# A tail of top-1 experts: other places among the last layered passes, a mixed order behind them, and two waits at what the scratch needs

**Profiler page.** One profiled execution on the slowest core, in us unless ns is written; L12 is line 12 of the kernel. 1 busy time (PEld: TensorE's weight loads), 2 busy tenths in 40 slices (PEclk: granted clock), 3 DMA queues, 4 the chain that ended last, 5 costly groups with the idle time before them and its releaser, 6 DMA issues.

```text
span 2654.0 us, 43953 instructions
## 1 busy us (share of the span) xinstructions
PE 2418.2 (91%) x15747; PEld 1029.9 (39%) x15754; DVE 2017.3 (76%) x4111; ACT 1797.5 (68%) x3609; POOL 1080.3 (41%) x1342
## 2 busy tenths in 40 slices
PE   6999898999878899999999999999999999998776
PEld 3445454454612233333333333333333333333334
DVE  6778868878677788888888888888888888784323
ACT  4667657667335577777777777777777777777342
POOL 2544545445531344434444444434443334432211
PEclk9999999999868899999999999999999999999778
DMA  2000000000220122222222222212221212220000
GB/s 75 1 1 1 1 1 1 1 27 1 71 61 23 50 69 57 66 56 57 70 59 64 56 73 59 56 52 70 55 64 47 67 49 59 66 54 22 21 6 12
DMA packets 108562, 112.92 MB, mean 43 GB/s; under 512 B 15809, under 2 KB 96951, under 8 KB 107319
## 3 DMA queue, kind: packets, MB, share of 16 engines
q1 hardware_dynamic: 108345, 110.12, 15.1%
HBM read 14.80 MB, written 1.05 MB: 6 GB/s over the span
## 4 chain that ended last, share of the span: by engine, by line
PE 52%; DVE 24%; POOL 9%; issue 4%; ACT 4%; DMA 3%; SPq 2%; POOLq 0%; DVEq 0%; another core or an unknown queue 0%; ACTq 0%
DVE A L1609 9%; PE psum L1136 7%; PE psum L1119 5%; PE psum L1107 5%; PE psum L1042 4%; PE psum L1229 4%; PE psum L1236 3%; DVE A L1631 3%; PE psum L1017 3%; PE psum L1008 3%; DMA A<-A 3%; PE psum L932 3%; DVE nm L1477 2%; POOL A L2001 2%; PE psum L1201 2%
## 5 line engine op out<-in xcount | busy, mean ns | idle before, releaser
L1609 DVE TENSOR_REDUCE A<-psum 128x1 f32<-128x512 f32 x1536 | 994.8, 684 | 201.4 <-PE psum L1119 196.7
L1826 ACT ACTIVATE A<-psum 128x512 f32<-128x512 f32 x1536 | 820.5, 599 | 275.7 <-PE psum L1107 142.7
L1119 PE MATMUL psum<-A 64*128 64x512 bf16 x1536 | 486.7, 394 | 47.3 <-DVE A L1609 36.0
L1107 PE MATMUL psum<-A 64*128 64x512 bf16 x1536 | 417.7, 387 | 21.9 <-ACT A L1826 15.2
L1136 PE MATMUL psum<-A 128*9 128x512 f32 (+1 forms) x3072 | 405.7, 606 | 1.5 <-ACT A L1826 0.5
L1970 POOL TENSOR_TENSOR A<-A,rden 128x512 f32<-128x512 f32 x256 | 265.2, 1057 | 256.0 <-DVE rden L1494 256.0
L1119 PEld LDWEIGHTS psum<-A 64*128 64x128 bf16 x1536 | 125.0, 96 | 373.0 <-DVE A L1609 333.5
L1856 ACT ACTIVATE A<-psum 77x512 f32<-77x512 f32 x384 | 204.7, 595 | 36.1 <-PE psum L1191 34.0
L1767 ACT ACTIVATE A<-psum,nm 128x512 f32<-128x512 f32 x256 | 175.5, 686 | 75.4 <-DVE nm L1480 74.6
L2001 POOL TENSOR_TENSOR A<-A 128x512 f32<-128x512 f32 (+1 forms) x78 | 97.2, 1246 | 297.6 <-DMA A<-A 294.1
L1107 PEld LDWEIGHTS psum<-A 64*128 64x128 bf16 x1536 | 105.7, 94 | 251.7 <-ACT A L1826 103.3
(11 more groups left out here) (211 smaller groups left out, 3920.8 us busy)
## 6 DMA issues: line engine op xcount, KB each, us to landing
A<-A SPq DMA_DIRECT2D x456, 128.0 KB, 2.4
A<-A SPq DMA_DIRECT2D x336, 64.0 KB, 2.0
A<-zero SPq DMA_DIRECT2D x51, 128.0 KB, 2.3
wl<-in_wl SPq DMA_DIRECT2D x6, 1024.0 KB, 5.0
A<-A SPq DMA_DIRECT2D x36, 78.0 KB, 2.1
A<-in_nT SPq DMA_DIRECT2D x1, 1664.0 KB, 6.9
A<-in_w SPq DMA_DIRECT2D x2, 512.0 KB, 7.1
A<-in_w SPq DMA_DIRECT2D x1, 1024.0 KB, 6.0
```

Of the source, the lines that this page charges most:

```text
L1107: handle.matmul(bank(b), k_st[bt][lo:lo + ROW, h // 2, k * P:(k + 1) * P], q_st[m % 3][lo:lo + ROW, h // 2, :], start=True, stop=True).the ...
L1119: handle.matmul(bank(b), q_st[m % 3][lo:lo + ROW, pair, q * P:(q + 1) * P], k_st[bt][lo:lo + ROW, pair, :], start=True, stop=True).then_in ...
L1609: handle.tensor_reduce(nm[:, pair // 4, q, j, pair % 4:pair % 4 + 1], bank(3 + j), AX.X, ALU.max, negate=True).then_inc(mx, 1)
L1826: handle.activation(pT[:, block % 2, i % GROUP, :], bank(ring_of["scores", m, i]), ACT.Exp, scale=HD1 ** -0.5).then_inc(ex, 1)
```

**Starting point.**

| what | before |
|---|---|
| median of runs, us | 2654.75 |
| profiled execution: time, us | 2656.16 |
| profiled execution: span, us | 2654.0 |
| mean granted TensorE clock | 0.955 |
| TensorE busy, share of span | 91% |
| VectorE busy | 76% |
| ScalarE busy | 68% |
| GpSimd busy | 41% |

**Computes.**

```python
for i in range(NL):                       # 6 layers
    x = x + self_attention(adaln(x)) ; x = x + cross_attention(adaln(x), context)
    x = x + gelu(adaln(x) @ f1.T + f1b) @ f2.T + f2b
...
x_n = layernorm(x)                        # then the experts, on every token
logits = x_n @ gate_w.T ; sel = argmax(logits) ; rw = sigmoid(max(logits))
for e in range(8):
    xs = x_n * (rw * (sel == e))[:, None]
    out = out + (xs @ w_up[e].T) * silu(xs @ w_gate[e].T) @ w_down[e].T
x = x + out
```

**Change tried.** The tables give batches 0 and 1 other places, let some parts of batch 2 in among the passes, and list the rest under "last" in an order in which batches 2 and 3 are mixed. The helper yields that list in place of the batch-by-batch one. The sigmoids and products of VectorE wait for the scores of one step fewer; the copies of the second transposes wait for what the former waited for. The load of the experts' weights stands at another place of its queue.

```diff
         EXPERTS_TENSOR = {
...
-            ("f1", 0, 21): [("e_up", 0, 0)],
-            ("f2", 0, 21): [("e_up", 1, 0)],
-            ("scores", 63, 23): [("e_up", 2, 0)],
...
-            ("cross_max", 3, 23): [("e_up", 0, 1)],
-            ("cshift_turn", 0, 23): [("e_up", 1, 1)],
-            ("cross_scores", 2, 23): [("e_up", 2, 1)],
-            ("co_turn", 0, 23): [("e_up", 3, 1)],
-            ("cross_weigh", 2, 23): [("e_turn2", 0, 1)],
-            ("co_turn", 1, 23): [("e_turn2", 1, 1)],
-            ("catt_turn", 0, 23): [("e_turn2", 2, 1)],
-            ("co", 0, 23): [("e_turn2", 3, 1)],
-            ("f_turn", 0, 23): [("e_down", 0, 1), ("e_down", 1, 1)],
...
+            ("scores", 56, 23): [("e_up", 0, 0)],
+            ("scores", 59, 23): [("e_up", 1, 0)],
+            ("scores", 61, 23): [("e_up", 2, 0)],
...
+            ("cross_max", 2, 23): [("e_up", 0, 1)],
+            ("cross_max", 5, 23): [("e_up", 1, 1)],
+            ("cross_scores", 0, 23): [("e_up", 2, 1)],
+            ("cross_scores", 3, 23): [("e_up", 3, 1)],
+            ("catt_turn", 0, 23): [("e_turn2", 0, 1)],
+            ("f_turn", 0, 23): [("e_turn2", 1, 1), ("e_turn2", 2, 1), ("e_down", 0, 1), ("e_turn2", 3, 1), ("e_down", 1, 1), ("e_down",
+                2, 1)],
+            ("f1", 1, 23): [("e_down", 3, 1)],
+            "last": [("e_turn", 0, 2), ("e_logits", 0, 2), ("e_up", 0, 2), ("e_up", 1, 2), ("e_up", 2, 2), ("e_up", 3, 2), ("e_turn2",
+                0, 2), ("e_turn2", 1, 2), ("e_turn2", 2, 2), ("e_turn2", 3, 2), ("e_turn", 0, 3), ("e_down", 0, 2), ("e_down", 1, 2),
+                ("e_down", 2, 2), ("e_down", 3, 2), ("e_logits", 0, 3), ("e_up", 0, 3), ("e_up", 1, 3), ("e_up", 2, 3), ("e_turn2", 0,
+                3), ("e_up", 3, 3), ("e_turn2", 1, 3), ("e_down", 0, 3), ("e_turn2", 2, 3), ("e_down", 1, 3), ("e_turn2", 3, 3),
+                ("e_down", 2, 3), ("e_down", 3, 3)],
         }
         EXPERTS_SCALAR = {
...
-            ("cshift_out", 0, 23): [("e_turned", 0, 1), ("e_weight", 0, 1), ("e_sigmoid", 0, 1)],
-            ("cross_exp", 0, 23): [("e_sigmoid", 1, 1)],
-            ("cross_exp", 5, 23): [("e_sigmoid", 2, 1)],
-            ("cross_exp", 12, 23): [("e_sigmoid", 3, 1)],
...
+            ("cshift_out", 0, 23): [("e_weight", 0, 1), ("e_sigmoid", 0, 1), ("e_sigmoid", 1, 1)],
+            ("cross_exp", 0, 23): [("e_sigmoid", 2, 1)],
+            ("co_out", 1, 23): [("e_sigmoid", 3, 1)],
...
         EXPERTS_VECTOR = {
...
+            ("cross_max", 3, 23): [("e_mul", 0, 1)],
+            ("cdivide", 0, 23): [("e_mul", 1, 1), ("e_mul", 2, 1), ("e_stats", 0, 2)],
             ("cdivide", 1, 23): [("e_mul", 3, 1)],
-            ("x_f", 0, 23): [("e_sum", 0, 1)],
+            ("x_f", 0, 23): [("e_norm", 0, 2), ("e_sum", 0, 1)],
+            "last": [("e_top", 0, 2), ("e_pick", 0, 2), ("e_mul", 0, 2), ("e_mul", 1, 2), ("e_mul", 2, 2), ("e_stats", 0, 3), ("e_mul",
+                3, 2), ("e_norm", 0, 3), ("e_sum", 0, 2), ("e_top", 0, 3), ("e_pick", 0, 3), ("e_mul", 0, 3), ("e_mul", 1, 3), ("e_mul",
+                2, 3), ("e_mul", 3, 3), ("e_sum", 0, 3)],
         }
         EXPERTS_POOL = {
...
             ("f_norm", 0, 23): [("e_mul2", 0, 1), ("e_mul2", 1, 1), ("e_mul2", 2, 1), ("e_mul2", 3, 1)],
+            "last": [("e_power", 0, 2), ("e_mul2", 0, 2), ("e_mul2", 1, 2), ("e_mul2", 2, 2), ("e_mul2", 3, 2), ("e_power", 0, 3),
+                ("e_mul2", 0, 3), ("e_mul2", 1, 3), ("e_mul2", 2, 3), ("e_mul2", 3, 3)],
         }
         EXPERTS_SYNC = {
-            ("q_zero", 0, 23): [("experts", 0, 0)],
+            ("cshift_rows", 0, 20): [("experts", 0, 0)],
         }
...
-            for bt in range(B):
-                for name, i in all_guests[0 if bt == B - 1 else -1]:
-                    if (name, i, bt) not in seen:
-                        yield name, i, STEPS - B + bt
...
+            for name, i, bt in (guests or {}).get("last", ()):
+                yield name, i, STEPS - B + bt
...
                 if name == "e_mul":
...
-                    dve.wait_ge(sc_ps, 64 * DONE_ROWS)
+                    dve.wait_ge(sc_ps, 64 * (DONE_ROWS - 1))
...
                 if name == "e_sigmoid":
                     act.wait_ge(e_rw, bt + 1)
-                    act.wait_ge(sc_ps, 64 * DONE_ROWS)
+                    act.wait_ge(sc_ps, 64 * (DONE_ROWS - 1))
...
                 if name == "e_turned2":
                     act.wait_ge(e_hT, QT * bt + i + 1)
+                    act.wait_ge(sc_ps, 64 * DONE_ROWS)
```

More of the change, by code:

```diff
@@ L531, in build @@
         EXPERTS_TENSOR = {
-            ("scores", 40, 23): [("e_turn", 0, 0)],
-            ("cross_max", 0, 22): [("e_logits", 0, 0)],
-            ("f1", 0, 21): [("e_up", 0, 0)],
-            ("f2", 0, 21): [("e_up", 1, 0)],
-            ("scores", 63, 23): [("e_up", 2, 0)],
[L537 to L546, removed]
-            ("cross_max", 3, 23): [("e_up", 0, 1)],
-            ("cshift_turn", 0, 23): [("e_up", 1, 1)],
-            ("cross_scores", 2, 23): [("e_up", 2, 1)],
-            ("co_turn", 0, 23): [("e_up", 3, 1)],
@@ L551, in build @@
-            ("cross_weigh", 2, 23): [("e_turn2", 0, 1)],
-            ("co_turn", 1, 23): [("e_turn2", 1, 1)],
-            ("catt_turn", 0, 23): [("e_turn2", 2, 1)],
-            ("co", 0, 23): [("e_turn2", 3, 1)],
-            ("f_turn", 0, 23): [("e_down", 0, 1), ("e_down", 1, 1)],
-            ("f1", 0, 23): [("e_down", 2, 1)],
-            ("f1", 2, 23): [("e_down", 3, 1)],
+            ("co", 0, 21): [("e_turn", 0, 0)],
+            ("scores", 52, 23): [("e_logits", 0, 0)],
+            ("scores", 56, 23): [("e_up", 0, 0)],
@@ new lines, in build @@
+            ("scores", 59, 23): [("e_up", 1, 0)],
+            ("scores", 61, 23): [("e_up", 2, 0)],
+            ("cshift_turn", 0, 22): [("e_up", 3, 0)],
+            ("cross_scores", 0, 22): [("e_turn2", 0, 0), ("e_turn2", 1, 0)],
+            ("cross_scores", 3, 22): [("e_turn2", 2, 0)],
+            ("cross_scores", 14, 22): [("e_turn2", 3, 0)],
+            ("cross_weigh", 2, 22): [("e_turn", 0, 1)],
+            ("co", 0, 22): [("e_down", 0, 0)],
+            ("cross_max", 0, 23): [("e_down", 1, 0), ("e_down", 2, 0), ("e_logits", 0, 1), ("e_down", 3, 0)],
@@ L558, in build @@
         }
         EXPERTS_SCALAR = {
-            ("exp", 41, 23): [("e_turned", 0, 0)],
-            ("exp", 52, 23): [("e_weight", 0, 0)],
-            ("exp", 56, 23): [("e_sigmoid", 0, 0)],
+            ("exp", 50, 23): [("e_turned", 0, 0)],
+            ("exp", 56, 23): [("e_weight", 0, 0), ("e_sigmoid", 0, 0)],
             ("exp", 59, 23): [("e_sigmoid", 1, 0)],
@@ L573, in build @@
-            ("cross_exp", 12, 23): [("e_sigmoid", 3, 1)],
-            ("co_out", 1, 23): [("e_turned2", 0, 1)],
-            ("catt_out", 0, 23): [("e_turned2", 1, 1)],
-            ("f_mod", 0, 23): [("e_turned2", 2, 1), ("e_turned2", 3, 1)],
+            ("cross_exp", 0, 22): [("e_turned2", 0, 0)],
+            ("cross_exp", 11, 22): [("e_turned2", 1, 0)],
+            ("cross_exp", 15, 22): [("e_turned2", 2, 0)],
+            ("co_out", 1, 22): [("e_turned", 0, 1)],
+            ("f_mod", 0, 22): [("e_turned2", 3, 0)],
@@ new lines, in build @@
+            ("cshift_out", 0, 23): [("e_weight", 0, 1), ("e_sigmoid", 0, 1), ("e_sigmoid", 1, 1)],
+            ("cross_exp", 0, 23): [("e_sigmoid", 2, 1)],
+            ("co_out", 1, 23): [("e_sigmoid", 3, 1)],
+            ("f_mod", 0, 23): [("e_turned2", 0, 1), ("e_turned2", 1, 1), ("e_turned2", 2, 1), ("e_turned2", 3, 1)],
+            "last": [("e_turned", 0, 2), ("e_weight", 0, 2), ("e_sigmoid", 0, 2), ("e_sigmoid", 1, 2), ("e_sigmoid", 2, 2),
+                ("e_sigmoid", 3, 2), ("e_turned2", 0, 2), ("e_turned2", 1, 2), ("e_turned2", 2, 2), ("e_turned2", 3, 2), ("e_turned", 0,
+                3), ("e_weight", 0, 3), ("e_sigmoid", 0, 3), ("e_sigmoid", 1, 3), ("e_sigmoid", 2, 3), ("e_turned2", 0, 3),
+                ("e_sigmoid", 3, 3), ("e_turned2", 1, 3), ("e_turned2", 2, 3), ("e_turned2", 3, 3)],
@@ L577, in build @@
         }
         EXPERTS_VECTOR = {
-            ("cq_rope", 0, 22): [("e_stats", 0, 0)],
+            ("max", 55, 23): [("e_stats", 0, 0)],
             ("x_co", 0, 21): [("e_norm", 0, 0)],
-            ("cross_max", 1, 22): [("e_top", 0, 0), ("e_pick", 0, 0)],
-            ("x_f", 0, 21): [("e_mul", 0, 0)],
-            ("cross_max", 2, 22): [("e_mul", 1, 0)],
+            ("cross_max", 1, 22): [("e_top", 0, 0)],
+            ("x_f", 0, 21): [("e_pick", 0, 0), ("e_mul", 0, 0), ("e_mul", 1, 0)],
@@ L584, in build @@
             ("cross_max", 5, 22): [("e_mul", 2, 0)],
[L585 to L592, removed]
+            ("x_so", 0, 23): [("e_stats", 0, 1), ("e_mul", 3, 0), ("e_norm", 0, 1)],
@@ L593, in build @@
+            ("cross_max", 1, 23): [("e_top", 0, 1)],
+            ("x_f", 0, 22): [("e_pick", 0, 1), ("e_sum", 0, 0)],
+            ("cross_max", 3, 23): [("e_mul", 0, 1)],
```

(29 more changed lines are left out.)

**Estimate beforehand.** The prediction took dependences, not an engine, to bound the last 200 us, with batches 2 and 3 as private chains in sequence. 5.4 + 5.4 - 1.5 + 3 gave about 12 us saved: 2642.5 us, range 2633 to 2651.

**After the run.** Faster: a run takes 1.4% less time than it did.

| | before | after |
|---|---|---|
| median of the runs, us | 2655.94 | 2617.28 |
| lowest to highest, us | 2650.08 to 2659.04 | 2611.36 to 2622.51 |
| ratio after / before, 95% interval | | 0.9857 (0.9837 to 0.9877) |
| profiled execution: time / span, us | 2656.16 / 2654.0 | 2617.28 / 2615.1 |
| mean granted TensorE clock | 0.955 | 0.964 |

The account below looks back on a forecast made before the run.

Parts of the forecast that it names:

- Batch 2's statistics and norm ahead of the last residual add: After the last layered step: batch 2's transposes can start at about 2595.9 instead of 2601.27, saving 5.4 us.
- Batch 3's statistics and norm under batch 2's work: Behind the passes: batch 3's sum, statistics, power and norm go between batch 2's products, under its TensorE work, saving 5.4 us.
- the loss of some 1.5 us against it: TensorE waits for batch 3's norm, as GpSimd raises its variance only behind batch 2's four products; estimated at 1.5 us.
- The tail's total, 9.3 us: Behind the last layered step: two savings of 5.4 us each, for batches 2 and 3, less a 1.5 us wait.
- some 3 us: Late cross-attention: batch 1's sigmoids sit together, so two or three 1.28 us table loads among the cross exponentials go.
- The way to end slower: Last two steps: batch 1's products hold VectorE, its transposes delay the FFN; each over 15 us longer, about 2659 us; slower 0.07.

**Why the prediction was right on the direction and wrong on the size.**

The main cause of the measured outcome is the places of the experts of batches 0 and 1 among the last steps. An engine does its list in order, and before the change many of these parts stood ahead of parts that the layered chain was waiting for. Between step 21's cross-attention add and step 23's FFN add the change saves 32.2 us (173.7 to 141.5 us). With the new places alone, and the old order behind the passes, the kernel took 2628.49 us, ratio 0.9895 (0.986 to 0.9929); with only the new order behind the passes it took 2641.03 us, ratio 0.9932 (0.9906 to 0.9957). Of the 32.2 us, which the places alone bring about, 14.3 us are less idle time of TensorE and 18.0 us are less busy time with the same matmuls, at a mean granted clock of 0.84 in place of 0.75. What the order would give there at an unchanged clock, and what the clock gives back, no run separates.

In what follows the tail is the stretch from step 23's FFN add to the end.

- **Batch 2's statistics and norm ahead of the last residual add, 5.4 us: right.** Its transposes started 5.4 us after the start of that add and now start with it (2573.26 against 2573.29).
- **Batch 3's statistics and norm under batch 2's work, 5.4 us: right**, and so was the loss of some 1.5 us against it: TensorE now waits 1.2 us for batch 3's norm.
- **The tail's total, 9.3 us: too small; it saved 16.4 us (58.2 to 41.8).** The missing term is the clock, which was put at nothing. TensorE had stood idle for 5.46 and 5.44 us ahead of the two batches' first transposes, and the logits behind them took 1.87 us, where in the tail after they take 1.06 us or less. With matmuls that nothing uses put into these idle stretches of the old tail, the granted clock there went from about 0.8 to 1.00 and the tail from 58.2 to 52.1 us with no part moved: 6.1 us, where the forecast of the tail was 7.1 us short; the last 1 us stays open. The low clock, 0.83 and 0.81, stood in the rows that the prediction rested on, and its sum left the matmuls behind the idle stretches at the durations of that clock. The Trainium skill, "TensorE: Matmul & The Clock Gate", section "HAM oscillation", tells of a kernel whose waits for transfers bring each next burst of matmuls to the lower clock, and advises to restructure the loop so that TensorE stays at the higher one. The trace agrees, with 0.82 against 1.00 for the same tail, though the waits here were for the norm on VectorE and not for transfers.
- **The step that failed: "some 3 us" for what happens ahead of the tail.** The prediction counted only table loads that would vanish beside batch 1's sigmoids; 32.2 us were saved there. It read the chain's last 60 us and one table load, and never compared the late steps with an ordinary one: step 21 took 33.4 us from its cross-attention add to its FFN add where step 20 took 21.9 us, and that excess was there to be read; the change took 8.2 us of it away. With all of batch 1's parts put back, the stretch from step 22's cross-attention add to step 23's went from 58.0 to 73.6 us and the kernel to 2632.72 us, ratio 0.9918 (0.989 to 0.9947): 15.6 us for batch 1, of which the two vanished breaks of the exponentials, 2 x 3.3 us, are less than half. With batch 0's four up-projections alone put back ahead of step 21's f1 and f2, that step's FFN and the stretch behind it lost 6.4 us of the 16.2 us gained: TensorE waits 2.8 us for a product ahead of f2, and the up-projection and a part of f2 run at half clock. The other 10 us of batch 0's share were not taken apart; the traces show that one piece is a wait of TensorE for ScalarE, 2.90 us before and at most 0.30 us after, where the gate's sigmoid with its two table loads had stood amid the exponentials of the scores.
- **The way to end slower, batch 1's products and transposes holding up the last steps by over 15 us: at most a small part of it came.** From step 22's FFN add to step 23's next transposes (those of the shifts), the stretch with the cross maxima, among which batch 1's first product was moved up, it takes 14.4 us where it took 12.1 us. What follows, to step 23's cross-attention add, takes 24.6 us where it took 36.0.
- **What the prediction did not price: the weight load, some 5 us lost.** The load of 776 KB was moved to just ahead of a row copy on the same queue, and TensorE waited 3.11 us for that copy. With the load and the waits as before, the stretch from step 19's FFN add to step 21's self-attention add went from 31.5 back to 26.9 us, and with the stretch behind it from 121.2 to 115.6 us. The kernel took 2608.74 us, ratio 0.9813 (0.9785 to 0.9841), against 0.9857 (0.9837 to 0.9877) for the whole change; these intervals touch, so the stretches decide.
- **The two waits gave nothing**, as the same run shows: with them put back, every stretch behind step 21's cross-attention add stayed within 1 us. The sigmoids and products stand behind up-projections that TensorE issues after the scores in question.

**What to carry to other kernels.**

Where parts with slack are woven into in-order lists, put each one behind the part that the chain needs next and not ahead of it, and never ahead of one if it must first wait for another engine's answer. To price such a change, set the late stretches, landmark by landmark, against an undisturbed stretch of the same kind: the excess shows where better places can give something, but it is no bound: step 21's FFN, 11.5 us over an ordinary step, gave 8.2 us, and step 22's, 3.3 us over, gave 6.2 us. Where a stretch shows a low granted clock, price the parts at both clocks, and look at what each moved DMA now stands ahead of in its queue.

**What the runs showed of the hardware.**

- A tail in which TensorE was busy for 35.9 of 58 us, with idle stretches of up to 5.5 us, ran at a mean granted clock of 0.82, in part at the lower of the two levels (1.2 and 2.4 GHz), and with matmuls put into those stretches at 1.00: work that nothing uses made the tail 6 us shorter, 58.2 to 52.1 us.
- One load of 776 KB, queued 0.6 us ahead of a row copy of 128 KB (copies of that size land in 2.4 us in the median), kept that copy's reader waiting until 5.3 us after the copy was issued (2330.87 to 2336.13); with the load 18 us ahead the reader started 2.7 us after it (2324.72 to 2327.38).
- A switch of ScalarE's table took 1.28 us, and the next activation began 0.01 to 0.02 us later. The Trainium skill, "ScalarE: Activation LUTs", section "What ACT_TABLE_LOAD costs", gives the same 1283 ns and a further drain of about 1380 ns for each switch; the load agrees with the trace, the drain does not show between these back-to-back activations, and the measurement decides.
